# Two-layer gated cross-attention block: the order of block moves, key scaling and a weight remainder

## What was changed

Three edits. In odd steps SyncE stores the first half of the blocks, loads it back, and only then stores and loads the second; even steps keep the old order. The scaling of the next pair's keys goes from the end of the even step on VectorE to the odd step, behind the bias (step 0 keeps it). On GpSimd the remainder of the next group's key-value weights goes from the start of step 5's work to behind the remainder of what came back and the root of the queries' norm, just ahead of the query weights' remainder; TensorE now waits for its two halves one by one.

```diff
             def move_blocks(n):
-                for c in range(2):
+                def send(c):
                     sp.wait_ge(blocks_ready, 2 * dma_before(n) + c + 1)
 ...
-                for c in range(2):
+                def fetch(c):
                     sp.wait_ge(blocks_sent[c], 16 * (dma_before(n) + 1))
 ...
+                send(0)
+                if n % 2 == 0:
+                    send(1)
+                fetch(0)
+                if n % 2 == 1:
+                    send(1)
+                fetch(1)
@@ GpSimd, one_group
-                    if b == 5 and before_end(g, b, 3):
-                        wkv_low(g + 1)
                     if n >= 1 and by_dma(n - 1):
                         back_low(n - 1)
 ...
                     if b == 5 and before_end(g, b, 3):
+                        wkv_low(g + 1)
                         wq_low(g + 1)
@@ VectorE, one_group
                     bias_of(n, b)
                     queries_ahead = b % 2 == 1 and before_end(g, b, 1)
+                    if queries_ahead:
+                        k_scale(next_pair)
 ...
                         k_norm(next_pair)
 ...
-                        k_scale(next_pair)
-                        if isinstance(g, int) and g == 0 and b == 0:
+                        if n == 0:
+                            k_scale(next_pair)
                             rows_pair(3)
@@ TensorE
-            def kv_tile(pair, p, i, halves=False):
+            def kv_tile(pair, p, i, new_group=None):
 ...
-                    if halves and c == 2:
-                        pe.wait_ge(wkv_lo_ready, 2)
+                    if new_group is not None and c == 2:
+                        pe.wait_ge(wkv_lo_ready, 2 * new_group + 2)
 ...
-                if half == 0:
-                    if p == 0:
-                        pe.wait_ge(wkv_lo_ready, 1 if first else 2 * g + 2)
+                if half == 0 and p == 0:
+                    pe.wait_ge(wkv_lo_ready, 2 * g + 1)
 ...
-                kv_tile(pair, p, 2 * half, first)
+                kv_tile(pair, p, 2 * half, g if half == 0 and p == 0 else None)
```

## What the kernel has to compute

```python
# x, ctx: (8, 128, 512) f32; 32 query heads, 8 key-value heads of 128
def _L0_xattn_ref(latents, context, Wq, Wk, Wv, Wo, q_norm_w, k_norm_w):
    kv = jnp.concatenate([context, latents], axis=1)        # 256 rows for each of 8 batches
    q, k, v = latents @ Wq, kv @ Wk, kv @ Wv                # split into heads
    q, k = rms_norm(q, q_norm_w), rms_norm(k, k_norm_w)     # over the 128 of a head
    scores = jnp.einsum('bhgqd,bhkd->bhgqk', qg, k) / np.sqrt(128)
    probs = jax.nn.softmax(scores, axis=-1)
    out = jnp.einsum('bhgqk,bhkd->bhgqd', probs, v)
    return out @ Wo
x = x + tanh(g_xattn[0]) * _L0_xattn_ref(_layernorm(x), ctx, ...)
x = x + tanh(g_ffn[0]) * _L0_ffn_ref(_layernorm(x), ...)         # ternary weights, int8 cuts
x = x + tanh(g_xattn[1]) * _L1_xattn_ref(ctx, ctx, _layernorm(x))
x = x + tanh(g_ffn[1]) * _L1_ffn_ref(_layernorm(x), ...)         # 16 routed experts, 2 shared
```

## Baseline

| what | value |
|---|---|
| time, median of 3 runs | 1218.44 us (1217.64 to 1220.53) |
| the profiled execution's own time | 1216.95 us |
| its span | 1215.1 us |
| granted TensorE clock in it | 0.999 |
| TensorE busy | 1141.1 us (94%) |
| VectorE busy | 928.8 us (76%) |
| ScalarE busy | 575.8 us (47%) |
| GpSimd busy | 484.1 us (40%) |
| chain that ended last: VectorE, TensorE, issue, ScalarE, DMA | 38%, 27%, 12%, 10%, 8% |
| `p_dram<-p_blocks`, 118 of them | 2.0 us each to landing |
| `p_back<-p_dram`, 118 of them | 2.9 us each to landing |

### Profiler output for the unedited kernel

One profiled execution on the slowest core, in us unless ns is written; L12 is line 12 of the kernel. 1 busy time (PEld: TensorE's weight loads), 2 busy tenths in 40 slices (PEclk: granted clock), 3 DMA queues, 4 the chain that ended last, 5 costly groups with the idle time before them and its releaser, 6 DMA issues.

```text
span 1215.1 us, 19589 instructions
## 1 busy us (share of the span) xinstructions
PE 1141.1 (94%) x6507; PEld 951.2 (78%) x6507; DVE 928.8 (76%) x2402; ACT 575.8 (47%) x1352; POOL 484.1 (40%) x415
## 2 busy tenths in 40 slices
PE   8998999999899899989989998998999999999998
PEld 7887777877787788877778887777788877778786
DVE  6878788777888787887887778888978767875355
ACT  5644554454445535444553544554544435543432
POOL 4434254452525344252534525253333312224542
PEclk9999999999999999999999999999999999999999
DMA  7032332333333233333323333223022312583316
GB/s 251 1 121 97 105 104 87 108 110 106 101 115 104 87 105 113 111 101 111 105 87 107 111 113 98 94 78 115 1 84 78 107 53 69 164 329 114 114 42 246
DMA packets 122664, 132.11 MB, mean 109 GB/s; under 512 B 10418, under 2 KB 87218, under 8 KB 122310
## 3 DMA queue, kind: packets, MB, share of 16 engines
q1 hardware_dynamic: 117078, 118.53, 29.6%
q0 software_dynamic: 3760, 8.40, 2.1%
q10 hardware_dynamic: 1728, 3.93, 0.8%
HBM read 91.50 MB, written 43.25 MB: 111 GB/s over the span
## 4 chain that ended last, share of the span: by engine, by line
DVE 38%; PE 27%; issue 12%; ACT 10%; DMA 8%; POOL 3%; SPq 1%; DVEq 0%; ACTq 0%; POOLq 0%
ACT probs L979 10%; DMA p_back<-p_dram 7%; DVE probs L1401 7%; DVE k_junk L1346 7%; DVE p_blocks L1387 5%; PE bank L2431 5%; PE bank L424 4%; PE bank L425 4%; PE bank L426 4%; DVE k_rows L1328 3%; DVE row_max L1364 3%; DVE q_lo L1357 3%; PE bank L2280 3%; POOL k_rstd L713 3%; PE bank L2443 2%
## 5 line engine op out<-in xcount | busy, mean ns | idle before, releaser
L750 POOL TENSOR_TENSOR pt_lo<-p_back,pt_hi 128x512 fp32r<-128x512 f32 x118 | 162.0, 1383 | 281.0 <-ACT pt_hi L968 280.7
L979 ACT ACTIVATE probs<-bank,exp_bias,q_rstd 128x256 f32<-128x256 f32 x256 | 140.7, 559 | 133.2 <-DVE exp_bias L1372 133.1
L424 PE MATMUL bank<-wkv_hi,kv_src_lo 128*128 128x256 f32 x512 | 145.0, 283 | 0.7 <-DVE kv_src_lo L1443 0.7
L425 PE MATMUL bank<-wkv_lo,kv_src_hi 128*128 128x256 f32 x512 | 144.9, 283 | 0.0
L426 PE MATMUL bank<-wkv_hi,kv_src_hi 128*128 128x256 f32 x512 | 144.9, 283 | 0.0
L968 ACT ACTIVATE pt_hi<-p_back 128x512 fp32r<-128x512 f32 x118 | 71.5, 637 | 150.5 <-DMA p_back<-p_dram 150.5
L1387 DVE STREAM_TRANSPOSE p_blocks<-probs 128x512 f32<-128x512 f32 x118 | 127.2, 1098 | 2.0
L424 PE MATMUL bank<-wo_hi,o_lo 128*128 128x512 f32 x256 | 106.9, 418 | 1.5 <-DVE o_lo L1393 1.5
L1401 DVE TENSOR_SCALAR probs<-probs,row_inv 128x256 f32<-128x256 f32 x256 | 103.1, 466 | 2.3
L426 PE MATMUL bank<-wo_hi,o_hi 128*128 128x512 f32 x256 | 101.7, 397 | 0.0
L424 PE MATMUL bank<-wq_hi,kv_src_lo 128*128 128x512 f32 x256 | 100.2, 391 | 1.4 <-DVE k_lo L1333 1.4
(11 more groups left out here) (303 smaller groups left out, 3068.7 us busy)
## 6 DMA issues: line engine op xcount, KB each, us to landing
p_dram<-p_blocks SPq DMA_DIRECT2D x118, 256.0 KB, 2.0
p_back<-p_dram SPq DMA_DIRECT2D x118, 256.0 KB, 2.9
weights<-r_w SPq DMA_DIRECT2D x16, 768.0 KB, 9.0
wq_raw<-wq SPq DMA_DIRECT2D x28, 256.0 KB, 3.8
wo_raw<-wo SPq DMA_DIRECT2D x28, 256.0 KB, 3.6
wkv_raw<-wkv SPq DMA_DIRECT2D x14, 256.0 KB, 3.7
gu_raw<-w_gate SPq DMA_DIRECT2D x10, 256.0 KB, 3.3
gu_raw<-w_up SPq DMA_DIRECT2D x10, 256.0 KB, 3.8
```

What stands on the lines that cost most here:

```text
L424: eng.matmul(out_ap, a_lo, b_hi, start=start, stop=False)
L425: eng.matmul(out_ap, a_hi, b_lo, start=False, stop=False)
L750: pool.tensor_tensor(pt_cols(pt_lo, c), back_rows(c), pt_cols(pt_hi, c).bitcast(F32), ALU.subtract)\
L979: act.activation(probs[:, h, :], scores_ps[h // 2][:, (h % 2) * 256:(h % 2) * 256 + 256], ACT.Exp, bias=exp_bias[:, h:h + 1], scale=q_rstd ...
```

## A guess before measuring

The prediction took TensorE's idle time in the attention, hanging on VectorE's odd step, as what can be won. 16.4 + 13 + 14.4 - 14 = about 30 us, so 1218.4 - 30 = 1189 us, range 1174 to 1210.

## Timing with the edit

New time over old: 0.9362, so faster.

The changed kernel takes 1141.16 us (median of 4 runs, 1140.05 to 1142.35) against 1218.76 us: 77.6 us less, a ratio of 0.9362 (95% interval 0.9346 to 0.9378). The forecast was 1189 us, with a range of 1174 to 1210 us.

The account below looks back on a forecast made before the run.

Parts of the forecast that it names:

- The bound: What can be won is TensorE's idle time in the attention, hanging on how early VectorE gets through the odd step.
- the three kinds of wait: TensorE's attention waits: 22.6 us for the queries' remainder, 16.4 us for copied query rows, 14.4 us in seven waits.
- the sum, 16.4 + 13 + 14.4 - 14: Row wait gone 16.4, queries' remainder wait cut 13, seven waits gone 14.4, late remainders charged 14: about 30 us gained.
- VectorE's gain: In the attention, VectorE gains about 1.12 + 0.44 = 1.56 us, less some collisions with GpSimd.
- The charge of 14 us: GpSimd's key-value remainder comes late and its other work slides back 2.54 us: 2 us per group, 14 in seven.
- The credit: Moved scaling removes VectorE's 1.12 us wait for the keys' root; moved remainder removes TensorE's seven waits, 14.4 us.
- The slower case: GpSimd's late remainders stall TensorE twice 2.54 us per group, 36 us in seven, ending near 1229 us; slower chance 0.08.

## Looking back

### Why the prediction was wrong

The main cause of the gain is the early load alone. With only the stores and loads of odd steps reordered the kernel took 1141.7 us, the time of the whole change (1141.16 us). In the kernel before, the first half of an odd step's blocks came back only behind the second half's store, and ScalarE took it in ahead of the next step's exponentials. ScalarE's waits for returned halves from 60 to 740 us (total us, times, longest), in the kernel before and with the early load alone:

```profile
ACT pt_hi L968 <- DMA p_back<-p_dram: 130.1, 25, 6.2
```

```profile
ACT pt_hi L977 <- DMA p_back<-p_dram: 39.0, 35, 3.1
```

This wait stood in a loop through ScalarE, VectorE and the block move that took 25.8 us per pair of steps, against the 23.8 us that TensorE needs. The chain of work in the kernel before shows it, from one load of a first half to the same load two steps on, 479.04 to 504.82 us, without a matmul in it:

```profile
479.04 2.77 DMA p_back<-p_dram
...
481.89 0.04 ACT pt_hi L968
...
482.43 1.14 ACT probs L979 x4
...
484.74 0.19 DVE row_inv L1398
...
490.36 1.02 POOL k_rstd L713
...
491.40 0.87 DVE k_rows L1328 x4
492.28 1.21 DVE row_max L1364 x2
...
494.17 1.84 ACT probs L979 x7
...
503.35 1.03 DVE p_blocks L1387
...
504.40 0.33 SPq L550
...
504.82 2.84 DMA p_back<-p_dram
```

With the early load the loop is shorter than TensorE's work, and nearly all of TensorE's waits for the queries disappear. The same chain over one pair with the early load alone, 400 to 424 us, is TensorE alone, as it is in the changed kernel from 410 to 435 us.

- **The bound.** The forecast said that what can be won is TensorE's idle time in the attention, its waits for the queries' remainder, for the copied query rows and at the turned keys, and that all three hang on VectorE's odd step. As to where the gain lies, that held: the three kinds of wait, 53.4 us as the profile of the kernel before lists them from 60 to 810 us, are gone, and TensorE's share of the chain went from 27% to 81%.
- **The size of the waits.** The forecast summed the idle time that the profile lists. A wait costs more. Two matmuls on either side of a wait for the queries' remainder, kernel before, and the same two products in the changed kernel:

```profile
501.57 0.39 PE L426 MATMUL bank<-pt_hi,v_hi 128*128 128x512 f32 x1
502.81 0.39 PE L424 MATMUL bank<-k_hi,q_lo 128*128 128x256 f32 x1 [0.86 <-DVE q_lo L1357]
```

```profile
434.43 0.40 PE L426 MATMUL bank<-pt_hi,v_hi 128*128 128x512 f32 x1
434.67 0.28 PE L424 MATMUL bank<-k_hi,q_lo 128*128 128x256 f32 x1
```

From start to start it is 1.24 us against 0.24: 1.0 us lost where 0.86 is listed, since the listed idle begins only at the modelled end of the matmul. The Trainium skill says of these ends, in "Perfetto Trace Analysis", section "Tensor Engine Instruction (MATMUL, LD_WEIGHTS)", that the profiler estimates them from the instruction's size and an SBUF delay. These rows agree: the matmul at 434.43 us is listed with 0.40 us, and the next one starts 0.24 us after it. In the whole attention the three kinds of wait are listed with 58.0 us in 68 waits (24.9, 17.9 and 15.2 us). Taken from the starts of the same matmuls in both traces, those that went cost 28.7, 22.2 and 16.5 us, some 67 us of the 76.8 us by which the two profiled spans differ (1215.1 and 1138.3 us). The new waits for the late remainders take back 5.7 us; the rest of the difference is spread over smaller waits and the matmuls behind the waits.
- **The step that failed: the sum, 16.4 + 13 + 14.4 - 14, and in it VectorE's gain.** The forecast said that the early load ends the even step's wait of 2.87 us for the exponentials, and then counted VectorE's gain as 1.12 + 0.44 = 1.56 us, the two waits that the moved scaling ends. The early load stood in that gain at nothing. So the sum took only a little more than half of the wait for the queries' remainder, 13 of the 22.6 us listed; it went whole, 28.7 us by the starts. With the scaling moved alone TensorE's listed waits from 60 to 810 us do fall much as the forecast had it, for the query rows from 16.4 to 0.4 us and for the queries' remainder from 22.6 to 13.7 us, the latter by less than half. What the sum left out is what the early load adds. The forecast followed one odd step, in which the scaling's own 0.87 us stays ahead of normalising, and not the loop: with the even step's wait cut from 2.87 to 1.10 us, VectorE in the changed kernel comes to the odd step before TensorE has its scores, and waits 1.84 us for them. A chain that is ahead of its limit leaves no remainder of a wait.
- **The charge of 14 us** for GpSimd's late remainders, 2 us per group, was too large: TensorE's new waits for them are 3.5 us listed in all, 5.7 us by the starts. With only the remainder moved they are 6.5 us listed.
- **The credit.** The forecast gave VectorE's wait for the keys' root (1.12 us ahead of the scaling) to the moved scaling, and the 14.4 us at the turned keys to the moved remainder. Alone these edits do help: 49 us with only the scaling moved (1170.5 us), 8.6 us with only the remainder moved (1211.35 us). But neither is needed beside the early load. With the load alone the 1.12 us wait for the root is still there and TensorE does not feel it, and the scaling at the end of step 4 of a group, where GpSimd's remainder met it, falls from 2.94 to 0.88 us because VectorE is through before GpSimd's remainder starts.
- **The other side.** The slower case, GpSimd's remainders stalling TensorE by 36 us, did not come.

Of the 78 us that the early load brings by itself, 58 us come with the exponentials moved ahead of the returned half on ScalarE and nothing loaded sooner (1157.9 us). The traces point for the rest to GpSimd's remainders of the returned halves, which hold up VectorE's normalising: 1.14 us alone, 3.1 to 3.3 us where it meets both. With only the exponentials moved it meets both in 19 of 30 even steps, with the early load alone in 7. No run took this collision away by itself, so that part is read from the traces and not shown.

### What to carry to other kernels

Where engines hand work round from step to step, first find the loop's time and the time of the busiest engine alone; the difference (here 25.8 - 23.8 us per pair, and a few us per group) is what any edit can win, and edits to one loop overlap instead of adding up. Look in the loop for an engine that waits in order for data which its next work does not need, as ScalarE's exponentials waited here behind a load for another step. Read a wait from the starts of the instructions on either side of it, not from the listed idle time alone.

### What the runs showed of the hardware

VectorE's normalising (four `TENSOR_SCALAR` of 128x256 on SBUF) took 1.14 us with GpSimd idle and, in the kernel with only the exponentials moved ahead, 3.32 us beside 2.63 us of GpSimd's remainders; the scaling of the keys took 0.88 us alone and, in the kernel before, 2.94 us beside 2.54 us of a remainder. The 32x32 transposes showed no such loss: one took 1.12 us beside GpSimd's remainders, two in a row 2.09 us without them. The Trainium skill has this in "SBUF — State Buffer", section "Who interferes with whom": `tensor_scalar` can take the ports that VectorE shares with GpSimd, and whoever issues first keeps them for a whole instruction. The trace agrees: VectorE lost 3.32 - 1.14 = 2.18 us of GpSimd's 2.63 us, and 2.06 of 2.54 us. The forecast did not expect that a shift of VectorE by about 2 us can end such a collision, so that an edit gains or loses more than its own wait: with the early load alone VectorE's scaling starts 2.4 us ahead of the remainder with which it collided before.
